# Softmax numerators kept in PSUM and normalised by two operations, the first weights' high halves moved to ScalarE, and unit 0 and the first transfers in another order

## The diff under test

The exponentials are written back to PSUM, over the scores. The norm reads them there and writes `prob`: two operations over both sequences, with the reciprocal broadcast, in place of four in SBUF. For the four token weights ScalarE makes the high half and GpSimd only the low half. The transfers for the first chunk are issued in another order, and the positional table comes in two pieces. In unit 0 the combined projection of the next layer and the transposes come ahead of unit 1's projection, and the encoding tiles 5 and 6 both ahead of unit 0's maxima.

```diff
@@ -289,22 +290,22 @@
         def act_exp(act, u):
             act.wait_ge(row_max, u + 1)
             for b in range(2):
-                se.activation(prob[:, b * 384:b * 384 + P], ps[:, 2, b * P:b * P + P], ACT.Exp,
-                              bias=nmax[:, b:b + 1], accum_out=rsum[:, b:b + 1])
-                last = se.activation(prob[:, b * 384 + P:b * 384 + 384], ps[:, 3, b * S:b * S + S], ACT.Exp,
-                                     bias=nmax[:, 2 + b:3 + b], accum_out=rsum[:, 2 + b:3 + b])
+                x = ps[:, 2, b * P:b * P + P]
+                se.activation(x, x, ACT.Exp, bias=nmax[:, b:b + 1], accum_out=rsum[:, b:b + 1])
+                x = ps[:, 3, b * S:b * S + S]
+                last = se.activation(x, x, ACT.Exp, bias=nmax[:, 2 + b:3 + b], accum_out=rsum[:, 2 + b:3 + b])
             last.then_inc(exps, 1)
 
         def dve_norm(dve, u):
             dve.wait_ge(exps, u + 1)
             ve.reciprocal(rinv[:, :], rsum[:, :]).then_inc(inv_sum, 1)
             dve.wait_ge(inv_sum, u + 1)
-            for b in range(2):
-                x = prob[:, b * 384:b * 384 + P]
-                ve.tensor_scalar(x, x, rinv[:, b:b + 1], None, ALU.mult)
-                x = prob[:, b * 384 + P:b * 384 + 384]
-                last = ve.tensor_scalar(x, x, rinv[:, 2 + b:3 + b], None, ALU.mult)
-            last.then_inc(probs, 1)
+            out = prob.rearrange("p (b k) -> p b k", b=2)
+            w = rinv.rearrange("p (i b) -> p i b", i=2)
+            ve.tensor_tensor(out[:, :, 0:P], ps[:, 2, 0:S].rearrange("p (b k) -> p b k", b=2),
+                             w[:, 0, :].rearrange("p (b k) -> p b k", k=1).to_broadcast([P, 2, P]), ALU.mult)
+            ve.tensor_tensor(out[:, :, P:384], ps[:, 3, :].rearrange("p (b k) -> p b k", b=2),
+                             w[:, 1, :].rearrange("p (b k) -> p b k", k=1).to_broadcast([P, 2, S]), ALU.mult).then_inc(probs, 1)
 
         pT_view = ps[:, 4:6, 0:384]
 
...
@@ -1355,18 +1356,21 @@
                         mm.then_inc(done, 1)
             pe_scores(pe, 0)
             for u, (l, c) in enumerate(TOK):
+                if u == 0:
+                    tok_ew(pe, 0, 0)
+                    pe_transpose_probs(pe, 0)
                 if u < MU - 1:
                     tok_project(pe, u + 1)
                 if u in OUT_AT:
                     tok_out(pe, OUT_AT.index(u))
-                if l < LAYERS - 1:
+                if u > 0 and l < LAYERS - 1:
                     tok_ew(pe, u, 0)
                 if u > 0:
                     if TOK[u - 1][0] > 0:
                         pe.wait_ge(pt_lo, nth(*TOK[u - 1], (1, 2, 3)))
                     else:
                         pe.wait_ge(pT_split, u)
-                pe_transpose_probs(pe, u)
+                    pe_transpose_probs(pe, u)
                 if u == LN_UNIT:
                     pe.wait_ge(pr_lo, nth(*TOK[u - 1], (1, 2)))
                     pe.wait_ge(ew_lo, 2 * nth(*TOK[u - 1], (0, 1, 2)))
...
@@ -1397,29 +1401,52 @@
                 act.wait_ge(enc32, n + 1)
                 se.activation(tokT[0][:, n % KT, c * CH:c * CH + CH], tok_tmp[n % 4], ACT.Copy).then_inc(enc_hi, 1)
 
+        def tok_w_dst(i, x):
+            at = 8192 + x * 4096 + i * 1024
+            return wa[:, at:at + 1024]
+
+        def tok_w_act(act, i):
+            act.wait_ge(stg_full[i % 2], 16 * (i // 2 + 1))
+            se.activation(tok_w_dst(i, 0), stg[:, i % 2, 0:1024], ACT.Copy).then_inc(tw_hi, 1)
+
+        def tok_act_pT(act, u):
+            l, c = TOK[u]
+            if l == 0:
+                act.wait_ge(probs, u + 1)
+                se.activation(chunk_rows(0, c, 0), prob.rearrange("p (b k) -> p b k", b=2), ACT.Copy).then_inc(p1_hi, 1)
+                act.wait_ge(pT_ps, u + 1)
+                se.activation(chunk_rows(0, c, 1), pT_view, ACT.Copy).then_inc(pT_hi, 1)
+                act.wait_ge(p1_lo, nth(0, c, (0,)))
+            else:
+                act_pT(act, u)
+
         def tok_act(act):
-            cols_act(act, range(5))
+            cols_act(act, (0, 1))
+            tok_w_act(act, 0)
+            cols_act(act, (2, 3))
+            tok_w_act(act, 1)
+            cols_act(act, (4,))
             act_q(act, 0)
             act_k(act, 0)
-            cols_act(act, (5,))
+            cols_act(act, (5, 6))
             act_exp(act, 0)
-            cols_act(act, (6, 7))
+            cols_act(act, (7,))
+            tok_w_act(act, 2)
             for u, (l, c) in enumerate(TOK):
+                if u == 0:
+                    tok_act_ew(act, 0, 0)
+                    tok_act_pT(act, 0)
                 if u < MU - 1:
                     act_q(act, u + 1)
                     act_k(act, u + 1)
                 if u in OUT_AT:
                     tok_act_out(act, OUT_AT.index(u))
-                if l < LAYERS - 1:
+                if 0 < u and l < LAYERS - 1:
                     tok_act_ew(act, u, 0)
-                if l == 0:
-                    act.wait_ge(probs, u + 1)
-                    se.activation(chunk_rows(0, c, 0), prob.rearrange("p (b k) -> p b k", b=2), ACT.Copy).then_inc(p1_hi, 1)
-                    act.wait_ge(pT_ps, u + 1)
-                    se.activation(chunk_rows(0, c, 1), pT_view, ACT.Copy).then_inc(pT_hi, 1)
-                    act.wait_ge(p1_lo, nth(0, c, (0,)))
-                else:
-                    act_pT(act, u)
+                if 0 < u:
+                    tok_act_pT(act, u)
+                if u == 0:
+                    tok_w_act(act, 3)
                 if u == LN_UNIT:
                     ln_chunk(act, mix_act_copy, 0, 0)
                 if l < LAYERS - 1:
...
@@ -1462,6 +1489,8 @@
             for n in ns:
                 if n >= 4:
                     dve.wait_ge(enc_lo, n - 3)
+                if n == 1:
+                    dve.wait_ge(pet_in, 16)
                 c, kt = n // KT, n % KT
                 ve.scalar_tensor_tensor(tok_tmp[n % 4].rearrange("p (b t) -> p b t", b=2),
                                         tok_cols[:, c * CH:c * CH + CH].rearrange("p (b t) -> p b t", b=2), iota[:, kt:kt + 1],
...
@@ -1477,30 +1506,38 @@
                 dve.wait_ge(row_lo, r - 3)
             ve.scalar_tensor_tensor(tok_tmp[r % 4], row, tok_rows[:, r:r + 1], pe_rows[:, r % 2, :], ALU.is_equal, ALU.add).then_inc(row32, 1)
 
+        def tok_dve_pT(dve, u):
+            l, c = TOK[u]
+            if l == 0:
+                dve.wait_ge(p1_hi, nth(0, c, (0,)))
+                ve.tensor_tensor(chunk_rows(1, c, 0), prob.rearrange("p (b k) -> p b k", b=2), chunk_rows(0, c, 0),
+                                 ALU.subtract).then_inc(p1_lo, 1)
+                dve.wait_ge(pT_hi, u + 1)
+                ve.tensor_tensor(chunk_rows(1, c, 1), pT_view, chunk_rows(0, c, 1), ALU.subtract).then_inc(pT_split, 1)
+            else:
+                dve_pT(dve, u)
+
         def tok_dve(dve, chain, setup):
             cols_dve(dve, range(4))
             setup()
             cols_dve(dve, (4,))
             dve_q(dve, 0)
             dve_k(dve, 0)
-            cols_dve(dve, (5,))
+            cols_dve(dve, (5, 6))
             dve_max(dve, 0)
-            cols_dve(dve, (6, 7))
+            cols_dve(dve, (7,))
             dve_norm(dve, 0)
             for u, (l, c) in enumerate(TOK):
+                if u == 0:
+                    tok_dve_ew(dve, 0, 0)
+                    tok_dve_pT(dve, 0)
                 if u < MU - 1:
                     dve_q(dve, u + 1)
                     dve_k(dve, u + 1)
-                if l < LAYERS - 1:
+                if 0 < u and l < LAYERS - 1:
                     tok_dve_ew(dve, u, 0)
-                if l == 0:
-                    dve.wait_ge(p1_hi, nth(0, c, (0,)))
-                    ve.tensor_tensor(chunk_rows(1, c, 0), prob.rearrange("p (b k) -> p b k", b=2), chunk_rows(0, c, 0),
-                                     ALU.subtract).then_inc(p1_lo, 1)
-                    dve.wait_ge(pT_hi, u + 1)
-                    ve.tensor_tensor(chunk_rows(1, c, 1), pT_view, chunk_rows(0, c, 1), ALU.subtract).then_inc(pT_split, 1)
-                else:
-                    dve_pT(dve, u)
+                if 0 < u:
+                    tok_dve_pT(dve, u)
                 if u < MU - 1:
                     dve_max(dve, u + 1)
                 if l < LAYERS - 1:
...
@@ -1554,19 +1591,20 @@
         @block.sync
         def _(sp):
 
+            sp.dma_start(tok_cols[:, 0:CH], a["tok_cols"][:, 0:CH]).then_inc(consts_in, 16)
             sp.dma_start(mask32, a["consts"][:, P:P + 132]).then_inc(consts_in, 16)
-            sp.dma_start(peT.rearrange("p k t -> p (k t)"), a["consts"][:, K_PET:K_PET + KT * S]).then_inc(consts_in, 16)
-            sp.dma_start(tok_cols[:, 0:CH], a["tok_cols"][:, 0:CH]).then_inc(consts_in, 16)
+            sp.dma_start(peT[:, 0, :], a["consts"][:, K_PET:K_PET + S]).then_inc(consts_in, 16)
```

(20 more changed lines are left out.)

## What the kernel has to compute

```python
enc = one_hot(token_ids, 512) + sinusoidal_pe(256, 512)
for wq, wk in zip(Wq, Wk):                      # 4 layers, d_qk = 128
    q, k = enc @ wq, enc @ wk
    sims = einsum('bqd,bkd->bqk', q, k) / sqrt(128)
    attn = softmax(where(causal_mask, -1e9, sims))
    enc = einsum('bqk,bkd->bqd', attn, enc)
h = enc
h = h + rwkv_attention(layernorm(h))            # recurrent mixing, 16 heads
h = h + ternary_ffn(layernorm(h))
h = h + causal_attention(layernorm(h))          # 16 heads of 128, softmax as above
h = h + lut_glu(layernorm(h))
```

## Baseline

| what | value |
|---|---|
| time, median of 3 runs | 2535.74 us (2534.47 to 2537.93) |
| profiled execution, its own time | 2537.48 us |
| profiled execution, span | 2535.7 us |
| busy over the span | PE 93%, VectorE 66%, ScalarE 31%, GpSimd 15% |
| from 100 us to 300 us | PE busy in 26.2 to 31.1 of each 40 us, granted clock 0.80 to 0.91 |
| from 340 us to 600 us | PE busy all the time, granted clock 1.00 |

### Profiler output for the unedited kernel

How to read it: one execution, slowest core, us unless ns; L and a number is a source line. 1 busy time by engine, 2 the same in 40 slices (tenths; PEclk the granted TensorE clock), 3 DMA queues, 4 the chain that set the end, 5 groups by cost and what they waited for, 6 DMA issues and landing times.

```text
span 2535.7 us, 32666 instructions
## 1 busy us (share of the span) xinstructions
PE 2348.8 (93%) x12610; PEld 1210.5 (48%) x12610; DVE 1684.5 (66%) x3325; ACT 784.8 (31%) x1679; POOL 380.8 (15%) x424
## 2 busy tenths in 40 slices
PE   5877699999999998999979999999999997899999
PEld 3665344444444444444435555555555554444444
DVE  6576579998998876786345555555555555778622
ACT  4555512112122122333333333333333332211111
POOL 3343200000000411540040004001300300401000
PEclk8888899999999999999989999999999999999999
DMA  4535443333332440211010001000100100100001
GB/s 157 169 115 175 162 148 126 126 124 109 130 116 84 162 157 31 75 36 42 1 67 1 1 1 67 1 1 2 67 1 1 50 1 5 50 1 1 1 1 67
DMA packets 50610, 166.73 MB, mean 66 GB/s; under 512 B 3984, under 2 KB 16784, under 8 KB 41488
## 3 DMA queue, kind: packets, MB, share of 16 engines
q1 hardware_dynamic: 50448, 164.56, 18.3%
HBM read 137.28 MB, written 27.26 MB: 65 GB/s over the span
## 4 chain that ended last, share of the span: by engine, by line
PE 80%; DVE 12%; ACT 4%; issue 2%; POOL 1%; DMA 0%; SPq 0%; DVEq 0%; ACTq 0%; POOLq 0%
PE ps L664 20%; PE ps L238 12%; PE ps L1239 8%; PE ps L676 6%; PE ps L1090 6%; PE ps L1077 6%; PE ps L557 4%; PE ps L915 3%; PE ps L932 3%; PE ps L407 3%; PE ps L252 2%; PE ps L260 2%; PE ps L1111 2%; PE ps L250 1%; DVE work L306 1%
## 5 line engine op out<-in xcount | busy, mean ns | idle before, releaser
L664 PE MATMUL ps<-planes 128*128 128x512 f16 x1224 | 269.7, 379 | 0.0
L664 PE MATMUL ps<-planes,wa 128*128 128x512 f16 x1080 | 239.2, 381 | 0.7 <-DVE wsc L1825 0.7
L238 PE MATMUL ps<-planes,wa 128*128 128x512 f16 x840 | 201.5, 385 | 11.8 <-DVE planes L1459 11.8
L664 PEld LDWEIGHTS ps<-planes 128*128 128x128 f16 x1224 | 119.8, 98 | 141.5
L238 PE MATMUL ps<-planes 128*128 128x512 f16 x768 | 182.9, 382 | 1.6 <-issue 1.6
L704 ACT ACTIVATE work<-work 128x512 f16<-128x512 f32 x64 | 40.3, 630 | 438.8 <-DVE work L737 438.8
L664 PEld LDWEIGHTS ps<-planes,wa 128*128 128x128 f16 x1080 | 105.9, 98 | 126.7 <-issue 1.8
L292 ACT ACTIVATE work<-ps,nmax 128x128 f32<-128x128 f32 x160 | 58.5, 366 | 312.6 <-DVE nmax L287 312.5
L504 POOL TENSOR_TENSOR rstd<-rstd,half 128x4 f32<-128x4 f32 x16 | 17.2, 1078 | 896.0 <-DVE rstd L499 896.0
L801 DVE TENSOR_SCALAR work<-work,lutx,par 128x256 int32<-128x256 int32 x384 | 137.0, 431 | 0.0
L819 DVE COPY_PREDICATED work<-work 128x1024 f32<-128x1024 int16 x144 | 120.5, 837 | 21.3 <-DVE work L801 0.5
(11 more groups left out here) (190 smaller groups left out, 4337.1 us busy)
## 6 DMA issues: line engine op xcount, KB each, us to landing
planes<-rw SPq DMA_DIRECT2D x17, 2048.0 KB, 7.9
wa<-rw SPq DMA_DIRECT2D x15, 2048.0 KB, 7.2
stg<-in_rw_w SPq DMA_DIRECT2D x32, 512.0 KB, 3.8
stg<-in_ff_w SPq DMA_DIRECT2D x16, 1024.0 KB, 4.9
rw<-wa SPq DMA_DIRECT2D x16, 1024.0 KB, 6.7
stg<-in_mo_w SPq DMA_DIRECT2D x16, 1024.0 KB, 4.8
work<-in_glu_idx SPq DMA_DIRECT2D x48, 128.0 KB, 2.1
glu_dec<-work SPq DMA_DIRECT2D x48, 128.0 KB, 1.7
```

What stands on the lines that cost most here:

```text
L238: mm = te.matmul(ps[:, bank, :], w(i, kt), x(j, kt), start=(kt == 0 and n == 0), stop=(kt == KT - 1 and n == 2))
L664: mm = te.matmul(ps[:, what, :], rw_w(q, what, i, kt, m), mix[what][j][:, kt, at:at + CH], start=(kt == 0 and z == 0), stop=(kt == KT - 1 ...
```

## Timing with the edit

New time over old: 0.9898, so faster.

| | before | after |
|---|---|---|
| median of 4 runs each, us | 2536.37 (2534.47 to 2537.93) | 2509.89 (2509.36 to 2515.75) |
| ratio, 95% interval | | 0.9898 (0.9885 to 0.991) |
| profiled execution, its own time / span | 2537.48 / 2535.7 | 2510.17 / 2508.2 |
| VectorE busy in the span | 1684.5 | 1651.7 |
| end of the token stage (first matmul of the next) | 317.76 | 299.33 |

The kernel became 26.5 us faster. Of 27.5 us between the two spans, 18.4 us come by the end of the token stage and 9.2 us in the 64 attention rounds. The stages between the two were 2.2 us shorter and those behind the rounds 2.4 us longer, which cancels.

A forecast was written before the change was run, and what follows sets the result against it. The token stage, the first 317 us, was taken as a latency chain across engines, with TensorE full afterwards. Norm 10 us plus start 1 us gave 2535.7 - 11 = 2524.7 us, range 2516 to 2531 us.

The forecast's parts named there:

- the main term: Token stage, 40 to 320 us: the norm read from PSUM falls to 46% of its length, at most 13.3 us, 10 counted.
- the later attention: The 64 later rounds: four uncontended norm operations, near 1.0 us together, become 1.1 us under a full TensorE; counted as nothing.
- The quarter taken off for ScalarE standing close behind: Token stage: ScalarE's work of the same units follows closely, so three quarters of the norm's 13.3 us count: 10 us.
- The start: First matmul, waiting until 13.50 us for GpSimd's high halves of 2.08 us; ScalarE needs about half: 1 us gained.
- Unit 0's order: Token stage, unit 0: the new order frees TensorE of one wait and uncovers the eviction of k; counted as nothing.
- Exponentials written to PSUM: 64 later attention rounds: exponentials lengthened, 0.1 us a round more in each of four, 26 us, giving 2550 us; slower: 0.04.

## Afterwards

### Why the prediction was right in its main mechanism and too small

It forecast 2524.7 us and the kernel took 2509.9 us. The direction was right, and so was the main term's mechanism: a norm that GpSimd's work slows, and that reading PSUM frees. The size, 11 us against 26.5, was not. In the profiles 7.4 us of the shortfall lie in the token stage (18.4 us gained, 11 counted) and 9.2 us in the later attention, which was put at nothing.

- **The main cause is the norm's collision with GpSimd.** With the exponentials left in PSUM and the norm read from there, and nothing else changed, the kernel took 2511.5 us against 2536.8, and every norm 1.02 us. With GpSimd's low halves of the row encodings cut from 512 to 8 columns each and the norm as it was, the six stretched norms of the token stage fell from between 2.8 and 4.4 us to 1.0 us, and the time by 17.4 us. The Trainium skill, "SBUF — State Buffer", section "Who interferes with whom", says that VectorE and GpSimd share a second pair of SBUF ports, which an instruction holds for its whole length. A tensor-by-scalar operation in a mode that uses two ports takes it, a tensor-by-tensor operation takes its read side when both inputs lie in SBUF, and an operation outside those modes with at most one input in SBUF does not. With that rule four traces agree: four tensor-by-scalar operations in SBUF took 4.43 us, two tensor-by-tensor ones with both inputs in SBUF 2.74 us, two with one input in PSUM 1.02 us, and four tensor-by-scalar ones from PSUM 1.39 us, all beside the same GpSimd work.
- **The step that failed was to size the norm by its mean.** The prediction took 2 x 651 + 2 x 558 ns as the length in every unit, so a fall to 46%, and applied that to the 24.4 us that the norm held in the chain of waits that sets the token stage's time: at most 13.3 us, of which 10 were counted. There was no such unit. Of the fifteen in that stretch nine took 1.01 us, and six took 23.5 us together, which is nearly all of those 24.4 us. They fell to 6 x 1.02 = 6.1 us, a gain of 17.3 us. The minimum and the maximum of the line would have shown it: 341 and 1261 ns for the 256-wide operation.
- **The quarter taken off for ScalarE standing close behind was wrong.** With the norm alone changed the norms of the token stage gave up 17.3 us, and the stage ended 17.1 us earlier. With GpSimd's work shortened they gave up 17.4 us, and it ended 16.0 us earlier. So nearly all of it arrived, and not three quarters. That the sums fit this well is in part luck, since TensorE's clock moved too: with the norm alone changed, the stretch from unit 8's norm to unit 9's got 5.2 us shorter for 3.4 us of norm, at a granted clock of 1.00 in place of 0.81, and a later stretch got longer at a lower clock, as told below.
- **"In the later attention nothing" was wrong, by 9 us.** The prediction called the operations there uncontended, near 1.0 us together, under a full TensorE. In six of 64 rounds GpSimd was splitting the next heads' weights, and the norm took up to 3.69 us. In five of these the transposes stood waiting for it, 1.76 us in the first, with TensorE idle; the five waits add up to 7.5 us. The norms gave up 12.3 us in sum (77.6 to 65.3), and the stretch from the first round to the last fell from 830.3 to 821.1 us, and to 821.0 with the norm alone changed. That the undisturbed ones got no shorter (1.01 to 1.02 us) was right.
- **The start, counted as 1 us, brought nothing that can be measured by itself.** The first matmul came 0.67 us earlier, but with the token weights on ScalarE, the transfers and unit 0 in the new order and the norm as before, the kernel took 2538.0 us against 2536.8, with a ratio interval that holds 1. Beside the new norm they are worth 1.6 us between two medians, inside the noise. There the first units did run ahead (3.3 us at unit 3, against 1.3 us behind with the norm alone), and by unit 7 only 1.3 of those 4.6 us were left. The rest went in two stretches with a lower granted clock than with the norm alone: from unit 4's norm to unit 5's 17.04 us at 0.80 against 15.43 at 0.89, and from unit 6's to unit 7's 15.59 at 0.89 against 13.92 at 1.00. Unit 0's order, which was counted as nothing, was never tried by itself.
- **Exponentials written to PSUM, feared as the way to a slower kernel, got shorter**: 340 in place of 366 ns for 128 columns, 444 in place of 471 ns for 256.
- **A part of the token stage's gain was given back.** At unit 12's norm the changed kernel was 20.1 us ahead, at unit 14's only 17.4. The stretch below is the same work in both, 20 us apart; in the changed kernel TensorE had a lower granted clock there (0.74 against 0.90, a mix of 1.2 and 2.4 GHz) and was busier with about as many matmuls. Before and after, in us of PE busy, PEld, DVE, ACT, POOL, then the clock:

```profile
260.00:277.00 17.00, 12.89 (x112) 9.85 (x111) 7.02 (x15) 8.38 (x18) 1.96 (x2) 0.90 0.38 123
```

```profile
240.00:257.00 17.00, 14.92 (x108) 10.93 (x106) 5.32 (x11) 6.68 (x15) 1.90 (x2) 0.74 0.39 124
```

From unit 13's norm to unit 14's, seven traces fall in two groups. In the changed kernel, with the norm alone changed and with GpSimd's work shortened it took 26.61 to 26.64 us at a granted clock of 0.74. In the kernel before and with the norm as two operations from SBUF, as four from PSUM or put back, it took 23.94 to 23.96 us at 0.86. So 2.7 us go with the clock, whatever the norm, though no run set the clock by itself. How busy TensorE had been doesn't tell the groups apart: from 100 to 190 us it was busy 75.95 us in the changed kernel, 66.58 in the kernel before, and 75.68 with four operations from PSUM, which kept the clock and the lead. Why the clock fell stays open.

### What to carry to other kernels

A group's mean can hide two populations: read the minimum and maximum of a line, and look at what stands beside the longest, before a ratio is worked out from it. Where GpSimd works beside a chain, let VectorE's float32 links of that chain read their tensor from PSUM. One input in SBUF is no safe sign: each of the old norm's tensor-by-scalar operations had a single tensor input there, and they were the worst hit. Reading from PSUM costs a little more in quiet (1.39 against 1.01 us for four tensor-by-scalar operations) and saves about 0.86 us for each operation beside GpSimd work like this. Such waits are found in stages that look full on TensorE too: six rounds in 64 held 7.5 us of idle TensorE.

### What the runs showed of the hardware that was not expected

- The collision works instruction by instruction. VectorE's short operation takes about as long as the GpSimd operation beside it (0.98 to 1.26 us against 1.15 to 1.21 us). A norm in four pieces took 3.4 us more than in quiet (4.43 against 1.01 us) and one in two pieces 1.7 us more (2.74 against 1.03): 0.86 us a piece in both.
- Small GpSimd operations did no such harm. With low halves of 8 columns beside it (0.20 us each) the norm took 1.01 to 1.04 us, and in the first attention round of the kernel before, beside a GpSimd operation on 4 columns, 1.01 us.
- ScalarE's exponential is 26 or 27 ns shorter with its output in PSUM. Groups of ScalarE instructions in the attention, before and then after:

```profile
L294 ACT ACTIVATE work<-ps,nmax 128x256 f32<-128x256 f32 x116 | 54.6, 471 | 0.0
...
L292 ACT ACTIVATE work<-ps,nmax 128x128 f32<-128x128 f32 x116 | 42.4, 366 | 280.6 <-DVE nmax L287 280.6
```

```profile
L296 ACT ACTIVATE ps<-ps,nmax 128x256 f32<-128x256 f32 x116 | 51.5, 444 | 0.0
...
L294 ACT ACTIVATE ps<-ps,nmax 128x128 f32<-128x128 f32 x116 | 39.4, 340 | 280.6 <-DVE nmax L288 280.6
```

- A tensor-by-scalar operation on 256 columns of float32 took 475 ns from PSUM and 349 ns from SBUF in quiet. The Trainium skill, "VectorE: DVE Perf Modes", section "Why PSUM operands drop a tier", says that a float32 operation with an operand in PSUM runs at the plain rate and cannot use both read ports; the direction of the two lengths agrees with it.
